# The fourth attention's steps: turned heads in fours instead of in two halves

## The edit

The two halves are gone: TensorE's step is now natural heads 0 to 3, attend, turned heads 0 to 3 followed by their four band products, and the aside. ScalarE's exponents of a unit are one instruction over four banks instead of two over two banks each, and the semaphores `turned_made` and `exped` count units instead of halves. The banks and buffers are the same.

```diff
-    HALVES = ((2, 3), (0, 1))
...
-                def turned(u, half):
+                def turned(u):
...
                     if u >= 1:
-                        pe.wait_ge(s["exped"], 2 * (u - 1) + half + 1)
+                        pe.wait_ge(s["exped"], u)
                     n = width(kt)
-                    for j in HALVES[half]:
+                    for j in range(4):
                         r = slice(SLOT * j, SLOT * (j + 1))
                         pe.matmul(PS[:, BANK_B + j, 0:n], KS[r, g, b, WINDOW + kt * P:WINDOW + (kt + 1) * P],
                                   QS[r, g, b * S + kt * P:b * S + kt * P + n], start=True, stop=False,
                                   skip_group_check=True)
-                    for j in HALVES[half]:
+                    for j in range(4):
                         mm = pe.matmul(PS[:, BANK_B + j, 0:n], ident_b[:, :], bands[:, min(kt, 1), 0:n], start=False,
                                        stop=True, skip_group_check=True)
                     mm.then_inc(s["turned_made"], 1)
...
-                    pe.wait_ge(s["exped"], 2 * (u + 1))
+                    pe.wait_ge(s["exped"], u + 1)
...
                     if step < UNITS:
-                        natural(step, (0, 1))
-                    if 0 <= u < UNITS:
-                        turned(u, 0)
+                        natural(step, range(4))
                     if 0 <= u - AV_LAG < UNITS:
                         attend(u - AV_LAG)
-                    if step < UNITS:
-                        natural(step, (2, 3))
                     if 0 <= u < UNITS:
-                        turned(u, 1)
+                        turned(u)
...
-                    for half, (j, _) in enumerate(HALVES):
-                        act.wait_ge(s["turned_made"], 2 * u + half + 1)
-                        act.activation(PT[:, u % PT_RING, j:j + 2, 0:n], PS[:, BANK_B + j:BANK_B + j + 2, 0:n], ACT.Exp)\
-                           .then_inc(s["exped"], 1)
+                    act.wait_ge(s["turned_made"], u + 1)
+                    act.activation(PT[:, u % PT_RING, :, 0:n], PS[:, BANK_B:BANK_B + 4, 0:n], ACT.Exp)\
+                       .then_inc(s["exped"], 1)
```

## The program it belongs to

```python
def _L3_xattn_ref(query, kv, Wq, bq, Wk, bk, Wv, bv, Wo, bo, is_causal):
    B, S, D, H, W = (2, 1024, 256, 16, 16)
    ...
    Q = split_heads(query @ Wq.T + bq)
    K = split_heads(kv @ Wk.T + bk)
    V = split_heads(kv @ Wv.T + bv)
    ...
    scores = jnp.einsum('bhsd,bhswd->bhsw', Q, Kw) / np.sqrt(HD).astype(np.float32)
    if is_causal:
        mask = jnp.arange(W)[None, :] <= jnp.arange(s)[:, None]
        scores = jnp.where(mask[None, None], scores, -jnp.inf)
    attn = jax.nn.softmax(scores, axis=-1)
    out = jnp.einsum('bhsw,bhswd->bhsd', attn, Vw)
    out = out.transpose(0, 2, 1, 3).reshape(b, s, d)
    return out @ Wo.T + bo
```

## The kernel as it stood

| | |
|---|---|
| time, median of three | 2190.39 us |
| the profiled execution's own time | 2207.02 us |
| its span in the trace | 2205.2 us |
| TensorE matmul busy | 1797.7 us, 82% |
| VectorE busy | 903.7 us, 41% |
| ScalarE busy | 492.6 us, 22% |
| mean granted clock of TensorE | 0.856 |
| natural scores, L2135 | 512 matmuls, 86.4 us busy, mean 375 ns |
| turned scores, L2150 | 512 matmuls, 73.3 us busy, mean 366 ns |
| maxima on VectorE, L2229 | 256, 68.3 us busy, mean 304 ns |
| exponents on ScalarE, L2288 | 128, 51.4 us busy, mean 402 ns |

### Profiler output for the unedited kernel

One profiled execution on the slowest core, in us unless ns is written; L12 is line 12 of the kernel. 1 busy time (PEld: TensorE's weight loads), 2 busy tenths in 40 slices (PEclk: granted clock), 3 DMA queues, 4 the chain that ended last, 5 costly groups with the idle time before them and its releaser, 6 DMA issues. The chain is left out here.

```text
span 2205.2 us, 28753 instructions
## 1 busy us (share of the span) xinstructions
PE 1797.7 (82%) x9697; PEld 1087.2 (49%) x9698; DVE 903.7 (41%) x3616; ACT 492.6 (22%) x993; POOL 309.6 (14%) x254
## 2 busy tenths in 40 slices
PE   7888698994687875988699999735998499997598
PEld 4355554552233754555344444533665155664365
DVE  4999131222411134253536665371232413663400
ACT  2111431110211011242324444200110122331210
POOL 2775420002001000000201110001000410000000
PEclk7899799997767777899659999757999695999799
DMA  8200530111200000000401000352332300001001
GB/s 228 70 1 1 174 131 10 43 38 57 95 1 0 0 35 1 0 1 1 133 1 44 21 20 1 136 186 103 117 117 86 105 0 1 2 2 39 0 0 38
DMA packets 72318, 112.53 MB, mean 51 GB/s; under 512 B 7685, under 2 KB 52708, under 8 KB 70212
## 3 DMA queue, kind: packets, MB, share of 16 engines
q1 hardware_dynamic: 64382, 91.42, 12.8%
q0 software_dynamic: 4096, 11.54, 1.7%
q10 hardware_dynamic: 3718, 8.00, 1.1%
HBM read 92.44 MB, written 18.50 MB: 50 GB/s over the span
## 5 line engine op out<-in xcount | busy, mean ns | idle before, releaser
L1912 DVE CUSTOM_DVE_ANT_0 a_junk<-PS,a_masks 128x128 f32<-128x128 f32 (+3 forms) x256 | 115.6, 488 | 110.5 <-PE PS L1788 108.2
L187 DVE SCALAR_TENSOR_TENSOR resid<-PS,tanh_gates,resid 128x256 f32<-128x256 f32 x96 | 46.2, 483 | 271.3 <-PE PS L2401 119.6
L1987 ACT ACTIVATE a_PT<-PS,a_pen_cols 128x512 f32<-128x512 f32 (+3 forms) x256 | 120.8, 523 | 154.3 <-PE PS L1805 154.3
L1788 PE MATMUL PS<-a_KS,a_QS 32*128 32x512 f32 (+3 forms) x512 | 141.2, 543 | 13.6 <-DVE a_neg_max L1912 11.6
L1802 PE MATMUL PS<-a_QS,a_KS 32*128 32x128 f32 (+3 forms) x512 | 115.0, 527 | 0.0
L615 DVE CUSTOM_DVE_ANT_0 a_products<-PS,a_near 128x128 f32<-128x128 f32 x512 | 110.5, 285 | 7.2 <-PE PS L794 7.0
L1788 PEld LDWEIGHTS PS<-a_KS,a_QS 32*128 32x128 f32 x512 | 60.1, 206 | 75.9 <-DVE a_neg_max L1912 50.1
L2229 DVE CUSTOM_DVE_ANT_0 a_junk<-PS,a_masks 128x144 f32<-128x144 f32 x256 | 68.3, 304 | 68.2 <-PE PS L2135 67.8
L2757 POOL DMA_INDIRECT f_c_got<-expert_out,f_place x32 | 31.3, 979 | 416.1 <-PEq L2753 407.0
L2135 PE MATMUL PS<-a_KS,a_QS 32*128 32x144 f32 x512 | 86.4, 375 | 3.6 <-DVE a_neg_max L2229 2.8
L2658 PE MATMUL PS<-f_W,f_e_hidT 128*128 x368 | 83.3, 379 | 0.9 <-DVE f_e_hidT L2723 0.9
(11 more groups left out here) (467 smaller groups left out, 3584.8 us busy)
## 6 DMA issues: line engine op xcount, KB each, us to landing
f_e_brow<-in_L_ffn_b_dram SPq DMA_DIRECT2D x23, 512.0 KB, 4.0
f_W<-in_L_ffn_W_dram SPq DMA_DIRECT2D x8, 1024.0 KB, 11.9
f_e_xr<-expert_in SPq DMA_DIRECT2D x46, 128.0 KB, 2.1
expert_out<-f_e_y SPq DMA_DIRECT2D x46, 128.0 KB, 1.7
f_Wg<-in_L_ffn_gate_w_dram SPq DMA_DIRECT2D x2, 2048.0 KB, 15.0
f_Wu<-in_L_ffn_up_w_dram SPq DMA_DIRECT2D x2, 2048.0 KB, 20.3
f_Wd<-in_L_ffn_down_w_dram SPq DMA_DIRECT2D x4, 1024.0 KB, 13.7
a_KS<-in_ctx_key_slots_dram SPq DMA_DIRECT2D x4, 1024.0 KB, 7.1
```

The lines of the kernel that those rows point to most:

```text
L1788: pe.matmul(PS[:, i % RING_A, 0:n], QS[r, g, b * S + qt * P:b * S + (qt + 1) * P], KS[r, b % 2, g, 0:n], start=True, stop=True).then_inc(s ...
L1912: dve.tensor_tensor_reduce(junk[:, i % 4, 0:n], PS[:, i % RING_A, 0:n], masks[:, b % 2, qt, 0:n], -1.0, 3e38, ALU.add, ALU.min, neg_max[:, ...
L1987: act.activation(PT[:, u % PT_RING, j, 0:width(kt)], PS[:, BANK_B + j, 0:width(kt)], ACT.Exp, bias=bias).then_inc(s["exped"], 1)
```

## On the chip

Change in run time: +3.7%.

The changed kernel took 2267.64 us (median of four, 2263.36 to 2274.6) and the kernel before 2188.64 us beside it (median of four, 2179.6 to 2190.84): 79 us longer, a ratio of 1.0372, 95% interval 1.0332 to 1.0412. The profiled execution took 2266.99 us, with a span of 2264.9 us.

The account below looks back on a forecast made before the run. The prediction took TensorE as the limit, busy 49.97 of 50 us at full clock. It summed 2190.4 + 61 (longer steps) + 5 (slow-clock steps) - 4 (earlier starts) = 2252 us, range 2226 to 2274 in 8 of 10 cases.

Parts of the forecast that it names:

- the round trip through VectorE: Natural heads 2 and 3 wait for VectorE's maxima; the trip stays about 1.0 us a step with nothing filling it.
- partners on the other row groups: On TensorE, two natural heads run together with two turned heads on the other two 32-row groups before the change.
- the exponents were not on the path: ScalarE waits for TensorE and is not the limit, so one exponent call instead of two saves nothing on the path.
- The term of a step: On TensorE, attend, four turned heads and more bands behind the natural pair add 1.05 to 1.1 us a step.
- The two more bands: On TensorE, four band matmuls instead of two behind the natural pair, 0.23 us more a step.
- The 61 us of the sum: The longer TensorE step over the 58 steps in which natural and turned work overlap: 61 us.
- The 4 us that were taken off: A step without its neighbours' overlap might start the next sooner, at most 0.1 us each, 4 us back.
- the half-clock stretch: About a dozen steps at a granted clock of 0.56 lose 1.5 us each, 5 us more.

## Afterwards

### Why the direction and most of the size were right, and the clock's part was not

**The cause.** The changed kernel is 79 us slower because TensorE's order lengthened the step of the fourth attention, from 10.89 to 14.55 us in four steps at full clock, and because more of these steps ran at half clock (a granted clock of 0.50, 1.2 in place of 2.4 GHz), about 123 us of them instead of 14 to 48. The first part, counted as if all steps ran at full clock, is 0.915 us a step, 53 us over the 58 steps in which natural and turned work overlap. The second, what half clock adds to that, is worked out below as 25 to 37 us; the two make 78 to 90, and the stage, from its first natural score to its last exponents, grew by 76 us against one trace of the kernel before and by 88 against the other.

**That the round trip through VectorE would be left uncovered: right, and shown.** The prediction said that natural head 2 would still start about 1.0 us after head 0, with nothing to fill the time. It starts after 1.08 us (1.07 before), and for 0.56 of them no matmul runs. The prediction had read 0.23 us of idle time into the step before. That was the weight loads' own wait; the same row is 0.78 us after the change. The matmuls lacked next to nothing before: in the whole stage 2.8 us of their idle time was put down to the maxima, and 29.0 us after. With attend alone moved back into that gap the kernel took 2224.4 us, 43 less than the changed one, and four steps 12.20 us. So 2.35 of the 3.66 us go back to that one move. It fills 0.38 us a step of the wait. The other 0.2 us a step we put down to turned heads that can again start beside natural heads 2 and 3, which is argued from their starts and not shown apart.

**That partners on the other row groups are worth something: right.** The prediction said that two natural heads run together with two turned heads on the other two groups. With the halves of the kernel before swapped, so that natural and turned heads need the same row groups, the kernel took 2236.7 us and four steps at full clock 11.92 us: 0.26 us a step, where 0.7 had been expected of that run. The first half of a step grew by 0.23 us (0.46 to 0.69 from natural head 0 to the bands). The second took 0.69 us from head 2 to the bands and had taken 0.58 to 0.71 before, so it had little to lose. At half clock the same swap costs 0.83 us a step (17.81 us in four steps against 14.49). The Trainium skill, on its page "TensorEngine Tiling (Array Packing)", section "Tiling Modes", says that different tiles can load weights and multiply in parallel. The traces agree: the natural and turned matmuls of one half start within 0.02 us of each other on different row groups (natural 1932.85, turned in the row below), and 0.35 us apart on the same ones (1986.19 and 1986.54).

```profile
1932.87 0.39 PE L2150 MATMUL PS<-a_QS,a_KS 32*128 32x144 f32 x2
```

**That the exponents were not on the path: right, and shown.** With the changed order and the exponents again in two instructions the kernel took 2271.1 us, and four steps 14.55 us, as in the changed kernel.

**The term of a step: 1.05 to 1.1 us forecast, 0.915 measured.** Attend behind the natural heads was forecast at 0.38 to 0.42 us and is 0.38; the group of four turned heads at 0.46 and is 0.46. The two more bands were forecast at 0.23 and are 0.12: four of them take 0.20 us to the weights of the next job, and two took 0.08 in the kernel before (1934.62 to 1934.70). The natural pair without partners takes 0.66 us from head 2 to what follows, not 0.70. The 61 us of the sum should have been 53. The 4 us that were taken off for an earlier start of the next step did not come: from a small job's four transposes to the next natural head it is 0.53 us in both kernels (1938.39 to 1938.92 before, 1998.88 to 1999.41 after).

**The step that failed: the half-clock stretch.** The prediction left it at a dozen steps, each 1.5 us longer, and so gave it 5 us. The price was near: a step at half clock is 1.26 us longer than one of the kernel before at half clock (19.52 against 14.49 us in four). What was wrong is the number of steps, about 25 in the changed kernel. There the granted clock is 0.50 from 1820 to 1930 us and partly so on both sides, 123 us in all; the two traces of the kernel before have 48 and 14 us. What a microsecond at half clock loses comes from the distances between VectorE's adds of the turned maxima, one in four steps: before, 14.49 us at half clock against 9.20 at full (the rows below, without the output projection, which adds 1.69 later on), a loss of 0.365; after, 19.52 against an estimated 12.86, the 14.55 less the same 1.69, a loss of 0.34. So the half clock costs 42 us in the changed kernel and 5 to 17.5 us in the kernel before, a difference of 25 to 37 us where 5 had been put. The range, 2226 to 2274 us, held the result because it was wide enough for a miss of 20 to 32 us in this term; the 8 us too much and the 4 us wrongly taken off largely cancel.

```profile
1879.48 0.69 DVE L2245 TENSOR_TENSOR a_QS<-a_QS,PS 128x512 f32<-128x512 f32 x1 [0.28 <-PE PS L2179]
1888.68 0.69 DVE L2245 TENSOR_TENSOR a_QS<-a_QS,PS 128x512 f32<-128x512 f32 x1 [0.28 <-PE PS L2179]
```

That the difference is not one of these three traces alone is borne out by the mean granted clock of whole executions: 0.848 to 0.852 in the four of the changed kernel, 0.856 to 0.877 in 29 of the kernel before. Middle values of 0.851 over 2266 us and 0.8665 over 2186 us make an estimated 675 and 584 us at half clock, 91 us more, and the stage has 75 to 109 us more in the traces.

**The same sum holds for the other orders.** With all turned heads, bands and attend in the wait, still in fours and with one exponent instruction, the kernel took 2227.3 us although a step at full clock is only 0.13 us longer: 8 us in 58 steps. Its 106 us at half clock lose 0.42 us each (16.77 us for four steps against 9.73), 45 us in all. Its stage was 244.0 us, 47 us longer than the 197.2 us of the second trace of the kernel before; 8, and 45 less that trace's 5, make 48. So work in fours as such is nearly free at full clock; where it stands in the queue decides. With natural and turned heads on the same row groups, 15 us from the longer steps and 49 us of loss at half clock (116 us at 0.43, from 17.81 us against 10.23), less the 5 to 17.5 of the kernel before, make 47 to 59, and that kernel was 48 us slower.

**What stays open.** Why the half-clock stretch was longer in each of these orders isn't shown. Idle time of TensorE isn't it, or not alone: with the partners on the same row groups TensorE was busy all the time, here in the windows of that trace, and had the half clock for 116 us:

```profile
1820.00:1920.00 100.00, 100.00 (x704) 66.63 (x703) 35.08 (x215) 21.86 (x57) 3.07 (x5) 0.50 0.00 1
```

The Trainium skill, "TensorE: Matmul & The Clock Gate", section "What's actually happening", says that the gate is set by how busy TensorE has been recently. By that rule a stretch with no idle time would be at full clock; this trace differs, at 1.2 GHz for 100 us while busy in all of them, and the measurement decides. Each other order has one trace, so the lengths between them (99 to 123 us) are not ranked here. And the two parts of the 2.35 us that moving attend gave back were read from one step of the timeline, not timed apart. When the same kernel took its turned heads in the order 2, 3, 0, 1, four steps stayed at 12.19 us, so which of them comes first makes no difference.

### What to carry to other kernels

When an engine's in-order queue has to wait for a round trip through another engine, the work that stands in the queue between the two halves of the trip can be worth its full length (attend's 0.38 us took the idle time here from 0.56 to 0.18); before grouping instructions, see what they were filling. Small matmuls on other row groups were nearly free beside each other: two natural heads alone took 0.44 us to the next job, and two natural with two turned ones 0.46. So the order of the queue is also a packing. And when a stage lies partly in a half-clock stretch, give that stretch a range of its own in the forecast: look at a second trace of the same kernel before taking its length as given.

### What the runs showed of the hardware that was not expected

The granted clock fell to 0.50 in this stage in all eight traces, each time after some 80 us in which it was near 1.00 and TensorE mostly busy (78.6 of the 83 us from 1727 to 1810 in the changed kernel). It stayed there for 14 to 48 us in the kernel before, and for 99 to 123 us in every kernel whose steps were longer, TensorE being busy for 0.92 to 1.00 of the time. For the same order it made a difference of 34 us between two executions, and with it the stage took 197.2 or 209.3 us.

Two matmuls on the same row groups start 0.35 us apart at full clock where those on different ones start 0.02 us apart, and yet giving up that overlap in both halves of a step cost 0.26 us a step at full clock. At half clock it cost 0.83 us: from the first natural head to the bands, the first half of the step then took 1.27 us in place of 0.80 (1862.87 to 1864.14, and 1857.34 to 1858.14), and so did the second half (1865.12 to 1866.39, and 1859.12 to 1859.92).
